# Finer waits, reordered split products and new instruction orders in a three-block transformer kernel on eight cores

### Which function is being tuned?

```python
def local_layer(x):                       # twice per call (DEPTH = 2)
    q, k, v = split(shift_token(x) @ wqkv)        # 8 heads of 64
    q, k = rotary_xpos(l2norm(q) * qs, l2norm(k) * ks)
    x = x + local_attention(q, k, v) @ wo         # window 64, causal, looks one window back
    h = layernorm(shift_token(x)) * g + b
    a, g = split(h @ w1 + b1)
    return x + (a * gelu(g)) @ w2 + b2            # 341 hidden channels

x = x + 0.5 * local(layernorm(x))
x = x + full_attention(layernorm(x))              # 16 heads of 8, causal softmax, 256 x 256
x = x + 0.5 * local(layernorm(x))
```

### What does the change do?

- The product of three matmuls becomes high by high, high by low weights, then low by high; the first two wait for the high part alone, and each column group of a bank is finished before the next is opened. The high part of a stream's state is counted in two halves.
- Other waits are cut in the same way: turning probabilities waits for two heads at a time, the values for each turned half, the product with wo runs by token halves (eight matmuls of 128 tokens for four of 256), W2 takes hidden chunks in the order in which they come, transposes of a normed tile wait for that tile. The reciprocal of the softmax sums is a step of its own (B), and ScalarE reuses its buffer after it.
- The mask matmuls of scores are issued ahead of the wait for q and k. The local mask is half as large; the masks are made first on GpSimd.
- The state of phases 0 and 6 is split straight out of the PSUM bank, and its copy to SBUF comes after that.
- ScalarE clears `between`, `spaced` and `wqk_hi` at the start, VectorE clears `wqk_lo`; GpSimd did the last two, VectorE the first two.
- Two of the three low weight parts of the first q, k and v move from VectorE to GpSimd, and two of those of the second layer from GpSimd to VectorE.
- The orders of all engines are new; `WARM` blocks go from 115 matmuls to 71.

```diff
-WARM.0.0.0.0.14 STATE.0.0.0.0.0 WARM.0.0.0.0.2 STATE.1.0.0.0.1 SCALES.0.0.0.0.2 WARM.0.0.0.0.1 Q.0.0.1.0.3 Q.0.0.0.0.4
...
+WARM.0.0.0.0.12 SCALES.0.0.0.0.0 STATE.0.0.0.0.1 STATE.1.0.0.0.2 WARM.0.0.0.0.2 Q.0.0.1.0.3 Q.0.0.3.0.4 Q.1.0.3.0.5
+WARM.0.0.0.0.3 Q.0.0.0.0.6 Q.1.0.2.0.0 Q.0.0.2.0.3 Q.1.0.0.0.2 VAL.1.0.1.0.4 VAL.1.0.0.0.6 VAL.0.0.0.0.1 VAL.0.0.1.0.6
...
                 for rows in (slice(0, HALF), slice(HALF, P)):
-                    both = mask_local[rows].rearrange("p o b j -> p (o b) j")
-                    select(both, 0, 1, -1, ALU.is_ge, MASKED)
-                    select(both, WINDOW, -1, 1, ALU.is_ge, MASKED)
-                nc.gpsimd.memset(mask_local[:, 0, 0, 0:WINDOW], MASKED).then_inc(sems["masked"], 1)
+                    select(mask_local[rows], 0, 1, -1, ALU.is_ge, MASKED)
+                    select(mask_local[rows], WINDOW, -1, 1, ALU.is_ge, MASKED)
+                nc.gpsimd.memset(mask_local[:, 1, 0:WINDOW], MASKED).then_inc(sems["masked"], 1)
 
...
                     act.wait_ge(sems["probs_turned"], later("probs_turned", turned_for(before)))
-                    act.wait_ge(sems["heads_scaled"], count("heads_scaled", sums_of(before)))
+                    act.wait_ge(sems["inverses_ready"], count("inverses_ready", inverses_of(before)))
 
...
                                                 bias=neg_max[:, u, row:row + 1], accum_out=prob_sum[:, u, row:row + 1])
-                last.then_inc(sems["probs_ready"], 1)
+                    if n % 2:
+                        last.then_inc(sems["probs_ready"], 1)
 
...
                 whole = last_step({"STATE", "W2"}, step)
-                name = "state_set" if whole[0] == "STATE" else "state_ready"
+                name = "bank_filled" if whole[0] == "STATE" else "state_ready"
                 act.wait_ge(sems[name], count(name, whole))
...
                     act.wait_ge(sems["bank_filled"], later("bank_filled", readers(before)))
-                for rows, of_state in shifted_halves(s):
-                    last = nc.scalar.activation(h_hi[SPLIT_OF[step]][rows, :], of_state, ACT.Copy)
-                last.then_inc(sems["high_ready"], 1)
+                for rows, of_state in shifted_halves(whole):
+                    nc.scalar.activation(h_hi[SPLIT_OF[step]][rows, :], of_state, ACT.Copy).then_inc(sems["high_ready"], 1)
 
...
                 if kind == "STATE":
-                    nc.scalar.activation(state[s][:, 1:T + 1], bank[:, 0:T], ACT.Copy).then_inc(sems["state_set"], 1)
+                    act.wait_ge(sems["low_ready"], count("low_ready", ("SPLIT",) + step[1:]))
+                    nc.scalar.activation(state[s][:, 1:T + 1], bank[:, 1:T + 1], ACT.Copy).then_inc(sems["state_set"], 1)
                 if kind == "LNT":
...
             act.wait_ge(cleared, 1)
+            for k in range(SETS):
+                nc.scalar.activation(between[k][0:HALF, 0], zeros[0:HALF], ACT.Copy)
+            nc.scalar.activation(spaced[:, 0].rearrange("p c q -> p (c q)"), zeros[:], ACT.Copy)
+            last = nc.scalar.activation(spaced[:, 1].rearrange("p c q -> p (c q)"), zeros[:], ACT.Copy)
+            for w in range(2):
+                last = nc.scalar.activation(wqk_hi[:, w].rearrange("p c q -> p (c q)"), zeros[:], ACT.Copy)
+            last.then_inc(pads_zeroed, 1)
             for step, part in ACT_ORDER:
...
 
+            def invert_sums(step):
+                unit = ("N",) + step[1:]
+                u = PROBS_OF[unit]
+                dve.wait_ge(sems["probs_ready"], later("probs_ready", exps_of(unit)))
+                nc.vector.reciprocal(prob_inv[:, u], prob_sum[:, u]).then_inc(sems["inverses_ready"], 1)
             def scale_local(step):
...
                     dve.wait_ge(sems["heads_turned"], count("heads_turned", before))
-                nc.vector.reciprocal(prob_inv[:, u], prob_sum[:, u]).then_inc(sems["vector_step"], 1)
-                dve.wait_ge(sems["vector_step"], count("vector_step", step))
+                dve.wait_ge(sems["inverses_ready"], count("inverses_ready", inverses_of(step)))
                 nc.vector.tensor_tensor(plain[:, PLAIN_OF[step]].rearrange("p (b d) -> p b d", d=LOCAL_D),
...
                 for t in range(TILES):
-                    last = nc.vector.tensor_scalar(normal[s][:, t], source[t], mean_var[s][:, t, 0:1], rstd[s][:, t:t + 1],
-                                                   ALU.subtract, ALU.mult)
-                last.then_inc(sems["normed"], 1)
+                    nc.vector.tensor_scalar(normal[s][:, t], source[t], mean_var[s][:, t, 0:1], rstd[s][:, t:t + 1],
+                                            ALU.subtract, ALU.mult).then_inc(sems["normed"], 1)
 
...
                     h = SPLIT_OF[step]
-                    dve.wait_ge(sems["high_ready"], count("high_ready", step))
-                    for rows, of_state in shifted_halves(s):
+                    for n, (rows, of_state) in enumerate(shifted_halves(last_step({"STATE", "W2"}, step))):
+                        dve.wait_ge(sems["high_ready"], count("high_ready", step, 1 - n))
                         last = nc.vector.tensor_tensor(h_lo[h][rows, :], of_state, h_hi[h][rows, :].bitcast(F32), ALU.subtract)
...
                 nc.vector.memset(state[s][:, 0:1], 0.0)
-            for k in range(SETS):
-                nc.vector.memset(between[k][0:HALF, 0], 0.0)
-            nc.vector.memset(spaced[:], 0.0)
+            nc.vector.memset(wqk_lo[:].bitcast(F32), 0.0).then_inc(pads_zeroed, 1)
             dve.wait_ge(zeroed, 2)
...
 
-            def split_matmul(dst, hi, lo, w_hi, w_lo, moving_weights):
-                for n, (h, w) in enumerate(((hi, w_hi), (lo, w_hi), (hi, w_lo))):
-                    lhs, rhs = (h, w) if moving_weights else (w, h)
-                    last = nc.tensor.matmul(dst, lhs, rhs, start=(n == 0), stop=(n == 2))
-                return last
+            def high_products(dst, hi, w_hi, w_lo, moving_weights, opens):
+                for n, w in enumerate((w_hi, w_lo)):
+                    lhs, rhs = (hi, w) if moving_weights else (w, hi)
+                    nc.tensor.matmul(dst, lhs, rhs, start=(opens and n == 0), stop=False, skip_group_check=True)
+            def low_product(dst, lo, w_hi, moving_weights):
+                lhs, rhs = (lo, w_hi) if moving_weights else (w_hi, lo)
+                return nc.tensor.matmul(dst, lhs, rhs, start=False, stop=True, skip_group_check=True)
+            def wait_low(prepared):
+                name = "low_ready" if prepared[0] == "SPLIT" else "split_ready"
+                pe.wait_ge(sems[name], count(name, prepared))
 
...
                     pe.wait_ge(sems["masked"], NTH["masked"]["MASKS", 0, 0, int(is_full(ph))])
-                if step in FIRST_SCORES and is_full(ph):
-                    pe.wait_ge(sems["stacked_ready"], later("stacked_ready", [("QF", s, ph - 1, k) for k in range(CHUNKS)]))
-                elif kind == "E":
-                    pe.wait_ge(sems["max_added"], later("max_added", added_for(step)))
-                elif not is_full(ph):
-                    pe.wait_ge(sems["qk_ready"], later("qk_ready", rotated_for(step)))
                 for x in banks_scored(step):
...
                 a = set_of(step)
+                def wait_factors():
+                    if kind == "E":
+                        pe.wait_ge(sems["max_added"], later("max_added", added_for(step)))
+                    elif is_full(ph):
+                        pe.wait_ge(sems["stacked_ready"], later("stacked_ready", stacked_for(step)))
+                    else:
+                        pe.wait_ge(sems["qk_ready"], later("qk_ready", rotated_for(step)))
                 if is_full(ph):
...
                 for half in range(2):
+                    first = int(n == half == 0)
                     for odd, bank in enumerate(filled):
...
                         nc.tensor.matmul(bank[HALF * half:HALF * (half + 1), :], ident_b[rows, rows],
-                                         mask_local[rows, half, n:n + 1].to_broadcast([HALF, CHUNKS, P]), start=True, stop=False, skip_group_check=True)
+                                         mask_local[rows, first:first + 1].to_broadcast([HALF, CHUNKS, P]), start=True, stop=False, skip_group_check=True)
+                wait_factors()
                 for c in range(CHUNKS):
...
                 bank = bank_for(step)
-                pe.wait_ge(sems["probs_ready"], count("probs_ready", ("X",) + step[1:]))
                 for n, block in enumerate(blocks_of(k)):
+                    if n % 2 == 0:
+                        pe.wait_ge(sems["probs_ready"], count("probs_ready", ("X",) + step[1:], 1 - n // 2))
                     last = nc.tensor.transpose(bank[:, P * n:P * (n + 1)], probs[:, u, block], ident[:])
...
                 else:
-                    for h in range(LOCAL_HEADS):
-                        for half in range(2):
-                            of_window = (val if half else between)[a][:, m]
```

(102 more changed lines are left out.)

270 lines of the change are left out of this document (134 added, 136 removed).

### Where does the old version spend its time?

The page is one execution under the profiler, slowest core; times in us unless marked ns, Lnnn a source line. Parts: engine busy times, 40 slices in busy tenths (PEclk is TensorE's granted clock), DMA queues, the critical chain, the costliest instruction groups (busy, mean ns, idle before and its releaser), DMA issues.

```text
span 259.8 us, 6708 instructions; the slowest of 8 cores (258.6 to 259.8 us)
## 1 busy us (share of the span) xinstructions
PE 238.6 (92%) x2478; PEld 175.9 (68%) x2478; DVE 200.7 (77%) x447; ACT 177.8 (68%) x529; POOL 127.5 (49%) x153
## 2 busy tenths in 40 slices
PE   6799998998989999899999999899999989999984
PEld 2476777785766878585755655587787757688862
DVE  7799986658999765689968649999655899975462
ACT  2457998945599997170784394798984549998630
POOL 3679991688999940202100009899110699911010
PEclk9889999999999999999999999999999999999999
DMA  5706600000040020000000000013000002110001
GB/s 112 213 0 146 196 4 3 0 3 0 0 114 20 0 64 3 0 4 0 0 3 0 4 3 0 3 36 86 6 0 3 0 0 64 43 25 0 3 11 30
DMA packets 6695, 7.77 MB, mean 30 GB/s; under 512 B 844, under 2 KB 4360, under 8 KB 6664
## 3 DMA queue, kind: packets, MB, share of 16 engines
q1 hardware_dynamic: 6664, 7.36, 11.3%
HBM read 3.94 MB, written 0.26 MB: 16 GB/s over the span
## 4 chain that ended last, share of the span: by engine, by line
PE 49%; DVE 22%; ACT 13%; issue 11%; POOL 3%; POOLq 0%; ACTq 0%
PE bank L1501 11%; ACT probs L1104 5%; PE unread L1743 4%; DVE parts L1406 4%; PE bank L1687 4%; PE bank L1638 4%; PE bank L1590 3%; PE bank L1718 3%; PE bank L1737 3%; PE bank L1609 3%; DVE sums L1414 3%; PE bank L1548 2%; PE bank L1566 2%; DVE h_lo L1395 2%; DVE neg_full L1291 2%
## 5 line engine op out<-in xcount | busy, mean ns | idle before, releaser
L962 POOL TENSOR_TENSOR rstd<-rstd,neg_half 128x2 f32<-128x2 f32 x14 | 10.1, 718 | 99.7 <-DVE rstd L1355 99.5
L970 POOL TENSOR_TENSOR sums<-sums,neg_half 128x8 f32<-128x8 f32 x32 | 54.7, 1710 | 2.7
L1104 ACT ACTIVATE probs<-bank,neg_max 128x128 f32<-128x128 f32 x128 | 45.5, 398 | 0.2
L1743 PE MATMUL unread<-zeros 128*128 128x512 bf16 x115 | 37.9, 411 | 2.0 <-POOL ident L951 2.0
L1406 DVE TENSOR_TENSOR parts<-bank,rope 128x1024 f32<-128x1024 f32 x32 | 38.7, 1217 | 0.1
L1104 ACT ACTIVATION_READ_ACCUMULATOR probs<-bank,neg_max 128x1 f32 x128 | 30.5, 238 | 0.0
L1176 ACT ACTIVATE squares<-bank 128x512 f32<-128x512 f32 x32 | 19.2, 602 | 11.3 <-PE bank L1501 11.0
L1501 PE MATMUL bank<-wqkv_hi,h_hi 128*128 128x512 f32 x48 | 21.9, 456 | 5.1 <-DVE h_lo L1395 4.9
L1291 DVE TENSOR_REDUCE neg_max<-bank 128x4 f32<-128x512 f32 x32 | 21.4, 685 | 5.5 <-PE bank L1566 5.5
L1414 DVE TENSOR_REDUCE sums<-squares 128x8 f32<-128x512 f32 x32 | 21.4, 679 | 3.6 <-ACT squares L1176 3.6
L1737 PE MATMUL bank<-ident,parts 128*128 128x128 f32 x128 | 19.0, 277 | 2.5 <-POOL parts L983 2.2
(11 more groups left out here) (168 smaller groups left out, 613.3 us busy)
## 6 DMA issues: line engine op xcount, KB each, us to landing
between<-val SPq DMA_DIRECT2D x24, 128.0 KB, 2.4
raw_qkv<-in_L_ffn_wqkv_dram SPq DMA_DIRECT2D x3, 256.0 KB, 4.6
raw_qkv<-in_L_ffn_wqkv_dram SPq DMA_DIRECT2D x1, 768.0 KB, 8.1
raw_w<-in_L_ffn_w_dram SPq DMA_DIRECT2D x2, 341.0 KB, 5.0
wo<-in_L_ffn_wo_dram SPq DMA_DIRECT2D x2, 256.0 KB
x_sb<-in_L_attn_x_dram SPq DMA_DIRECT2D x2, 128.0 KB, 3.1
rope<-in_rope_dram SPq DMA_DIRECT2D x1, 256.0 KB, 5.9
w<-in_L_ffn_w_dram SPq DMA_DIRECT2D x2, 128.0 KB
```

Source lines behind the costliest of these rows:

```text
L970: nc.gpsimd.tensor_tensor(sums[:, u], sums[:, u], neg_half[:], ALU.pow).then_inc(sems["norms_ready"], 1)
L1104: last = nc.scalar.activation(probs[:, u, row], bank[:, P * n:P * (n + 1)], ACT.Exp, bias=neg_max[:, u, row:row + 1], accum_out=prob_sum[: ...
L1743: nc.tensor.matmul(unread[:], zeros[:, 0:P], zeros[:], start=True, stop=True)
```

### How fast was the old version?

| | before |
|---|---|
| time, median of 3 runs | 262.65 us (261.52 to 262.76) |
| the profiled execution's own time | 261.68 us |
| its span on the slowest core | 259.8 us (cores 258.6 to 259.8) |
| granted TensorE clock, mean by core | 0.990 to 1.000 |
| TensorE busy | 238.6 us (92%), 2478 matmuls |
| TensorE weight loads busy | 175.9 us (68%) |
| VectorE busy | 200.7 us (77%), 447 instructions |
| ScalarE busy | 177.8 us (68%), 529 instructions |
| GpSimd busy | 127.5 us (49%), 153 instructions |
| DMA | 7.77 MB, mean 30 GB/s |

### What did the forecast say?

The prediction took a chain hopping between engines, 49% TensorE and 22% VectorE, as the bound. It summed 262.65 - 3 - 1 - 1.5 - 1 - 1 + 1 + 1 = 257.15, say 257 us, between 252 and 262.

### Faster or slower?

New time over old: 0.9532, so faster.

| | time, median | ratio to before, 95% interval |
|---|---|---|
| before | 262.65 us (261.52 to 262.76) | |
| after | 249.88 us (249.34 to 251.04) | 0.9532 [0.9478, 0.9586] |

The account below looks back on a forecast made before the run.

Parts of the forecast that it names:

- finer waits give 3 us there: TensorE's waits for the split state's low part and hidden values: both high products ahead of the low one save 3 us.
- 1 us at W2 and the transposes: Output product W2 and the transposes: starting on half their data saves 1 us.
- masks ahead of the factors 1 us: Attention scores: issuing score masks ahead of the factors saves 1 us more.
- The row of a wait is its size: TensorE's wait rows, 4.9 us in six waits and 1.0 us in three: the forecast took its 3 us from these.
- 44 filler blocks fewer give 1 us beyond the gaps they filled: Unread filler ahead of real work on TensorE: 115 blocks become 71, saving 1 us beyond the gaps it filled.
- Masks first, low weights on GpSimd and the split out of the bank give 1.5 us: At the start: one copy skipped, and earlier masks let GpSimd make low weights in VectorE's place, 1.5 us less.
- The product with wo in twice as many matmuls costs 1 us: Product with wo, 4% of the chain: twice as many matmuls of half the width add an estimated 1 us.
- Part of the gain turns into waits for VectorE, 1 us back: VectorE, 77% busy, keeps nearly all its work, so some gain becomes waits for it: 1 us added back.
- The rival: with less filler the granted clock falls, 266 us: 44 filler blocks fewer drop the clock in some stretches; with badly placed VectorE pieces, 266 us; chance of slower 0.12.
- The other half of the rival: New orders put VectorE's pieces of one sequence ahead of what the other's chain needs; part of 266 us, slower 0.12.

### Why the forecast of 257 us missed 249.9 us

**The main cause.** Fine waits and new orders pay only together. With the old orders the fine waits, together with the rest of the new code, brought 3.3 us (257.85 to 261.13 us in three runs). Here and below such a price is a difference of ratios to the kernel before, times 262.7 us. With the new orders and coarse waits the kernel took 268.2 us, 18.3 us more than with fine ones and slower than before. That the waits make this difference is shown: nothing else was changed. How they make it is read from the lists and traces. The new orders put fewer steps between a product and what feeds it: between the last turned heads and wo TensorE's list has 13 other steps before and 5 after, over eight products. That leaves TensorE less to do while the feeding step ends, and a wait for half of the data covers that gap. The largest part is the product with wo by token halves together with W2 by hidden chunks: with these two waits coarse the kernel took 257.77 us, 7.7 us more by the ratios, and TensorE sat idle 8.6 us more in front of them. Waiting for the low part only behind the high products is worth 4.0 us (253.09 us with that wait put back in front), transposes and values by halves 2.6 us (252.2 us). By difference about 4 us are left for the score masks ahead of the factors, the normed tiles and the high halves together, which were not tested one by one. Each of these prices is good to about 2 us.

The forecast, step by step:

- *TensorE's waits for the low part and the hidden values were 4.9 and 1.0 us, so finer waits give 3 us there and 1 us at W2 and the transposes, and masks ahead of the factors 1 us.* This is the step that failed. It priced a wait by its row under the old orders. For those orders it was about right: the whole of the new code brought 3.3 us with them. In the new orders the same waits are worth 18.3 us. The sum has no term for the orders beyond their filler; with coarse waits the new orders took 6 us more than the kernel before, and with fine ones they bring 9.0 us (the ratio falls from 0.9875 to 0.9532 when only the orders, and with them the engine that makes some low weights, change).
- *The row of a wait is its size.* Behind filler it is not. The kernel before, near its end (start us, us, idle time in brackets):

```profile
252.91 1.04 PE L1743 MATMUL unread<-zeros 128*128 128x512 bf16 x4
254.24 1.54 PE L1718 MATMUL bank<-hidden,w 128*128 128x256 f32 x6 [0.29 <-DVE hidden L1438]
```

  W2 shows 0.29 us of waiting, but four unread matmuls stood in front of it from 252.91 us on, 1.33 us earlier, and no other work. In the new kernel one block stands there, and W2's first chunks run while the last is made:

```profile
241.58 0.39 PE L1795 MATMUL unread<-zeros 128*128 128x512 bf16 x1
241.80 1.71 PE L1764 MATMUL bank<-hidden,w 128*128 128x256 f32 x6
```

  W2 takes 1.71 us there instead of 1.54, and starts 0.22 us after its filler block began, not 1.33 us.
- *44 filler blocks fewer give 1 us beyond the gaps they filled.* Wrong. With 41 blocks taken out of the kernel before and nothing else changed it took 263.32 us, 0.4% more (interval 0.15 to 0.68%), and the waits for the low part grew from 4.9 to 6.8 us. On cores at the full clock it made no difference (258.5 us on two cores against 258.8). That the new kernel can do with less filler because it has fewer gaps is a reading; no run gives it its old filler back.
- *Masks first, low weights on GpSimd and the split out of the bank give 1.5 us.* Right in kind, too small. Putting the masks and the low weights back, with the split still out of the bank, cost 3.5 us (253.53 us). In the new kernel GpSimd makes the local masks from 3.05 to 5.10 us, while it has nothing else to do, and VectorE is rid of two of its pieces at the start; the first product starts at 9.67 us instead of 11.22. The split out of the bank was not tested by itself.
- *The product with wo in twice as many matmuls costs 1 us.* Wrong: as the profile records them, eight matmuls of 256 columns took 1.97 us, sixteen of 128 took 2.01 us. Over eight such products this is under half a us, and the finer wait comes nearly free.
- *Part of the gain turns into waits for VectorE, 1 us back.* No run prices it, and the traces only fit it: in the last chain VectorE rose from 22% to 28% and GpSimd from 3% to 14%, TensorE fell from 49% to 39%. TensorE's largest wait in the new kernel is for q and k scaled by GpSimd, 2.6 us in seven times.
- *The rival: with less filler the granted clock falls, 266 us.* It did not in the new kernel: its cores ran at a mean granted clock of 0.990 to 1.000, the same as before. In the kernel before with 41 blocks taken out it did fall, by little: the mean over the cores went from 0.997 to 0.990, only 2 of 40 cores kept 0.999 or more, against 34 of 56, and the time rose by 1 us. The other half of the rival, orders that put VectorE's wrong piece ahead, was not tested; the new orders did come out slower than the old ones, at 268.2 us, but under coarse waits.

The overview page of the Trainium skill ("Trainium Architecture — The Big Picture", section "What this means for kernel authors") says that a matmul on TensorE does not hold up a copy on VectorE unless a semaphore is put between them. The runs agree as to what a semaphore wait can cost: the fine and the coarse version do the same operations in the same orders, and the place of the waits alone makes 18.3 us.

### What carries over to other kernels?

A wait and the order around it are one thing: under an order made for coarse waits, fine waits look worth little (3.3 us here), and an order made for fine waits is worse than the old one until they are there. So price a finer wait together with the order it allows, by looking for the steps that stand between a product and what feeds it, filler included, and add the filler in front of a waiting instruction to its idle time. Where a step gates everything of its stream, as wo and W2 do, starting on half of the data is the first thing to try: 7.7 us here for two waits, at no cost in streaming.

### What was new about the hardware?

- Halving the width of float32 matmuls of 128x256 cost next to nothing: as recorded, sixteen of 128 columns streamed in 2.01 us, eight of 256 in 1.97 us.
- At the full clock, filler was worth nothing in the kernel before: with 74 blocks instead of 115 the cores that kept the full clock took 258.5 us against 258.8. What it did was to keep more cores there (34 of 56 at 0.999 or more with it, 2 of 40 without).
- The same GpSimd instruction took 0.74 us in the kernel before and 0.29 us in the new one. First before, with VectorE's subtraction beside it, then after:

```profile
7.64 0.67 DVE L1239 TENSOR_TENSOR wqkv_lo<-raw_qkv,wqkv_hi 128x512 fp32r<-128x512 f32 x1
7.72 0.74 POOL L951 TENSOR_SCALAR_AFFINE_SELECT ident_b<-ident_b 128x128 bf16<-128x128 bf16 x1
```

```profile
2.34 0.91 DVE L1488 MEMSET wqk_lo<- 128x1024 f32 x1 [0.16 <-issue]
...
2.62 0.29 POOL L960 TENSOR_SCALAR_AFFINE_SELECT ident_b<-ident_b 128x128 bf16<-128x128 bf16 x1
```

  Beside a VectorE instruction with two SBUF inputs that had begun first it ended at 8.46 us, just behind VectorE's end at 8.31; beside a memset it took 0.29 us. The other cores of the kernel before separate the two: on cores 0, 2, 4 and 5 VectorE also began first, and it took 0.74 us; on cores 1 and 7 GpSimd began first (at 7.72 us, VectorE at 7.80 and 8.08), and it took 0.29 us. (On core 6 both began at 7.85 us, and it took 0.85 us.) The Trainium skill ("SBUF — State Buffer", section "SBUF: two separate sides") describes such a pair of instructions as taking turns at one shared pair of ports for their whole length. The trace agrees in kind: GpSimd's instruction took 0.45 us longer, where 0.59 us of VectorE's were left. For the masks this matters little: the four selections of the half-size mask took 2.05 us early in the new kernel, and 2.05 to 2.32 us in the run that made them late. Their early place counts, not their speed.
- It works the other way too. Two scalings of the rope table on VectorE took 0.75 us in the kernel before (core 3) with GpSimd at rest, and 1.85 us in the new one (core 4) while GpSimd made low weights from 11.29 us for 1.53 us:

```profile
11.26 1.85 DVE L843 TENSOR_TENSOR rope<-rope,exps_wide 128x256 f32<-128x256 f32 x2
...
11.29 1.53 POOL L1031 TENSOR_TENSOR wqkv_lo<-raw_qkv,wqkv_hi 128x512 fp32r<-128x512 f32 x1 [2.11 <-ACT wqkv_hi L1082]
```

  Here GpSimd began before the second scaling, which began at 11.60 us and ended at 13.11, just behind GpSimd's end at 12.82. Cores 1 and 6 show the same (1.86 and 1.85 us). On the five other cores of the new kernel VectorE began its first scaling 0.4 us ahead of GpSimd's piece, and the two took 0.76 us. So on three cores of eight part of what VectorE gives away at the start comes back to it as waiting, and the start gained all the same.
